# Layer 0 routing with the exponentials first and the modulations as products of raw weights; layer 1 with half of its expert tiles at constant addresses

### Which function is being tuned?

```python
# layer 0 routing feed-forward (T = 1024 tokens, D = 256, 512 experts)
queries = (hidden_states @ W_q).reshape(2, n, RETRIEVAL // 2)
routing = jnp.einsum('tnd,tdk->tnk', queries, keys)
scores2, idx2 = jax.lax.top_k(routing, TOP_K)              # TOP_K = 8
all_scores = (sx[:, :, None] + sy[:, None, :]).reshape(n, TOP_K * TOP_K)
scores, pk = jax.lax.top_k(all_scores, TOP_K)
ew = jnp.einsum('nh,nkh->nk', x, de)
ew = jax.nn.silu(ew) * jax.nn.softmax(scores, axis=-1)
experts_states = jnp.einsum('nk,nkh->nh', ew, ue).reshape(b, s, h)
...
# layer 1 feed-forward: 64 experts, 8 of them per token, inner width 96
order = jnp.argsort(flat_e)
xs = x[order // TOP_K]
gu = lax.ragged_dot(xs, jnp.swapaxes(gate_up_proj, 1, 2), group_sizes)
gate, up = jnp.split(gu, 2, axis=-1)
hact = jax.nn.silu(gate) * up
y = lax.ragged_dot(hact, jnp.swapaxes(down_proj, 1, 2), group_sizes)
out = jnp.zeros_like(x).at[tok].add(y * w[:, None])
```

### What was edited?

In layer 0's feed-forward, ScalarE makes all exponentials first and the eight silus after them, the weights get a buffer for each of the eight tiles, and TensorE does six inner products, the modulations (two accumulating products for each of 36 columns, on the weights as they were loaded, in place of one product on scaled and added weights), the first turn, the last two inner products and the other seven turns. VectorE finishes the modulations and gates only after all eight weight tiles are made. In layer 1's feed-forward every expert has one tile at a constant place (64 tiles); the 63 others follow in a list with owners, and the two kinds alternate. Placing the tokens takes three more VectorE operations.

```diff
@@ -149,8 +149,7 @@
         self.w_in = [k.shared(f"wmod_in{n}") for n in range(4)]
-        self.scaled, self.added, self.summed, self.copied = (
-            k.shared("mod_" + n) for n in ("scaled", "added", "summed", "copied"))
+        self.summed, self.copied = (k.shared("mod_" + n) for n in ("summed", "copied"))
 
@@ -161,26 +160,14 @@
 
-    def on_scalar(self, act, layers):
+    def on_tensor(self, pe, layers, bank):
+
         for n in layers:
-            act.wait_ge(self.w_in[n], 16)
-            for b in range(DB):
-                act.activation(self.w[n][:, b], self.w[n][:, b], ACT.Identity,
-                               scale=self.cs[:, n * DB + b:n * DB + b + 1]).then_inc(self.scaled, 1)
-
-    def add_blocks(self, eng, layers):
-        for n in layers:
-            w = self.w[n]
-            eng.wait_ge(self.scaled, DB * n)
-            eng.tensor_tensor(w[:, 0], w[:, 0], w[:, 1], ALU.add).then_inc(self.added, 1)
-
-    def on_tensor(self, pe, layers, bank):
-
-        for n in layers:
-            pe.wait_ge(self.added, n)
+            pe.wait_ge(self.w_in[n], 16)
             for j in range(6 * DB):
-                last = pe.matmul(self.k.bank[:, bank, n * 16 + j:n * 16 + j + 1], self.w[n][:, 0, tile(j)],
-                                 self.k.ones[:, 0:1], start=True, stop=True)
+                for b in range(DB):
+                    last = pe.matmul(self.k.bank[:, bank, n * 16 + j:n * 16 + j + 1], self.w[n][:, b, tile(j)],
+                                     self.cs[:, n * DB + b:n * DB + b + 1], start=(b == 0), stop=(b == DB - 1))
             last.then_inc(self.summed, 1)
@@ -1153,8 +1140,9 @@
 
-    INNER = [(e, 0, 6 + e % 2) for e in range(EB)] + [(e, 1, e) for e in range(EB)]
-    WT_BANKS = (4, 5, 4, 5, 4, 5, 6, 7)
+    INNER = [(n % EB, n // EB, bank) for n, bank in enumerate((6, 7, 0, 1, 2, 3, 6, 7))]
+    WT_BANKS = (4, 5, 0, 1, 2, 3, 4, 5)
+    MODS = 5
     with ExitStack() as outer:
@@ -1174,14 +1162,10 @@
             fe = sb("fe", [P, 2, E])
-            w = sb("w", [P, 2, E])
+            w = sb("w", [P, TT, E])
             later = range(1, 4)
...
             with nc.Block() as block:
-                @block.gpsimd
-                def _(pool):
-                    mods.add_blocks(pool, later)
-
                 @block.sync
@@ -1207,26 +1191,38 @@
                     last.then_inc(route_ready, 1)
-                    for n, (e, c, bank) in enumerate(INNER):
-                        if n in (2, 3):
-                            pe.wait_ge(s_act, n - 1)
+
+                    def inner_products(n):
+                        e, c, bank = INNER[n]
                         if bank == 2:
                             pe.wait_ge(route_copied, 1)
+                        if n >= 6:
+                            pe.wait_ge(s_act, n - 5)
                         for b in range(DB):
...
                         last.then_inc(s_ready, 1)
-                    pe.wait_ge(s_act, 4)
-                    mods.on_tensor(pe, later, 6)
-                    for t in range(TT):
+
+                    def turn_weights(t):
                         pe.wait_ge(weights_ready, t + 1)
-                        if WT_BANKS[t] < 6 and t >= 2:
-                            pe.wait_ge(s_gated, t - 1)
-                        elif t == 6:
+                        if t == 1:
                             pe.wait_ge(mods.copied, 1)
+                        elif 2 <= t < 6:
+                            pe.wait_ge(s_act, t + 1)
+                        elif t >= 6:
+                            pe.wait_ge(s_gated, t - 5)
                         for e in range(EB):
-                            last = pe.transpose(k.bank[:, WT_BANKS[t], tile(e)], w[:, t % 2, tile(e)], k.ident[:])
+                            last = pe.transpose(k.bank[:, WT_BANKS[t], tile(e)], w[:, t, tile(e)], k.ident[:])
                         last.then_inc(wt_ready, 1)
+
+                    for n in range(6):
+                        inner_products(n)
+                    mods.on_tensor(pe, later, MODS)
+                    turn_weights(0)
+                    for n in (6, 7):
+                        inner_products(n)
+                    for t in range(1, TT):
+                        turn_weights(t)
 
@@ -1242,11 +1238,6 @@
 
-                    act.preload_act_table(ACT.Silu)
-                    for n in range(4):
-                        inner(n)
-                    act.preload_act_table_set(EXP_LN)
-                    mods.on_scalar(act, later)
                     act.wait_ge(best_ready, 1)
@@ -1257,7 +1248,7 @@
                     act.preload_act_table(ACT.Silu)
-                    for n in range(4, 8):
+                    for n in range(8):
                         inner(n)
@@ -1308,20 +1299,15 @@
                         dve.wait_ge(sums_ready, t + 1)
-                        if t >= 2:
-                            dve.wait_ge(wt_ready, t - 1)
-                        wv = w[:, t % 2, :]
+                        wv = w[:, t, :]
                         step.link(dve, dve.scalar_tensor_tensor(wv, f[:, t % 2].rearrange("p i j -> p (i j)"),
...
                                           ).then_inc(weights_ready, 1)
-                        if 1 <= t <= 4:
-                            gate(t - 1)
-                        if t == 2:
-                            mods.finish(dve, later, 6)
-                    for t in range(4, TT):
+                    mods.finish(dve, later, MODS)
+                    for t in range(TT):
                         gate(t)
@@ -1618,6 +1604,8 @@
     END = (TILES + 1) * P
+    MORE = TILES - E
+    ORDER = [i // 2 + (E if i % 2 else 0) for i in range(2 * MORE)] + list(range(MORE, E))
     LOGITS, COUNTS, WT, EFF, PREFIX, TOTALS, LIST = 4, 5, 6, 4, 5, 6, 7
@@ -1662,6 +1650,7 @@
         base = sb("base", [P, E])
+        first_base = sb("first_base", [P, E])
         owner = sb("owner", [P, 1])
@@ -1702,7 +1691,7 @@
                     sp.wait_ge(s["y_copied"], i + 1)
-                    sp.dma_start(y_rows[tile(i)], yb[:, i % PUTS]).then_inc(y_stored[i % PUTS], 16)
+                    sp.dma_start(y_rows[tile(ORDER[i])], yb[:, i % PUTS]).then_inc(y_stored[i % PUTS], 16)
 
@@ -1718,6 +1707,8 @@
                 step.link(pool, pool.tensor_copy(tri[:], eff[:, 0:2].rearrange("p t e -> p (t e)")))
+                step.link(pool, pool.iota(first_base[:], pattern=[[-P, E]], base=END, channel_multiplier=0,
+                                          allow_small_or_imprecise_dtypes=True))
                 pool.sem_inc(s["made"], 1)
@@ -1738,7 +1729,7 @@
                     pool.indirect_dma_start(xg[:, i % GETS], None, table, bass.IndirectOffsetOnAxis(
-                        ap=listing[:, i:i + 1], axis=0)).then_inc(got[i % GETS], 16)
+                        ap=listing[:, ORDER[i]:ORDER[i] + 1], axis=0)).then_inc(got[i % GETS], 16)
                 for n in range(PUTS):
@@ -1810,7 +1801,14 @@
                 def load_owner(i):
-                    owner_reg[i] = pe.value_load(owner_of[0:1, i:i + 1], min_val=0, max_val=E - 1)
+                    if ORDER[i] >= E:
+                        at = ORDER[i] - E
+                        owner_reg[i] = pe.value_load(owner_of[0:1, at:at + 1], min_val=0, max_val=E - 1)
+
+                def of_owner(w, i):
+                    if ORDER[i] >= E:
+                        return w[:, bass.ds(owner_reg[i], 1)]
+                    return w[:, ORDER[i]:ORDER[i] + 1]
 
@@ -1818,7 +1816,7 @@
                         last = pe.matmul(k.bank[:, UP + i % 2, 0:2 * F], xt[:, i % 2, b],
-                                         up[:, bass.ds(owner_reg[i], 1), b, :], start=(b == 0), stop=(b == DB - 1))
+                                         of_owner(up, i)[:, :, b, :], start=(b == 0), stop=(b == DB - 1))
                     last.then_inc(s["up_ready"], 1)
@@ -1831,7 +1829,7 @@
                         pe.wait_ge(s["y_copied"], i - 1)
-                    pe.matmul(k.bank[:, Y + i % 2, 0:D], at[:, i % 2], experts.down[:, bass.ds(owner_reg.pop(i), 1), :],
+                    pe.matmul(k.bank[:, Y + i % 2, 0:D], at[:, i % 2], of_owner(experts.down, i),
                               start=True, stop=True).then_inc(s["y_ready"], 1)
@@ -1975,14 +1973,18 @@
                 dve.wait_ge(s["prefix_ready"], 1)
-                step.link(dve, dve.tensor_scalar(whole[:], k.bank[:, TOTALS, 0:E], P - 1.0, None, ALU.add))
+                step.link(dve, dve.tensor_scalar(whole[:], k.bank[:, TOTALS, 0:E], 1.0, -1.0, ALU.max, ALU.add))
                 step.link(dve, dve.tensor_scalar(whole[:], whole[:], 7, None, ALU.arith_shift_right))
...
                 step.link(dve, dve.tensor_tensor(base[:], end[:], tiles[:], ALU.subtract))
-                step.link(dve, dve.tensor_scalar(base[:], base[:], -float(P), float(END), ALU.mult, ALU.add))
-                step.link(dve, dve.tensor_tensor(p[:], over(base[:], TT), k.bank[:, PREFIX, :].rearrange(
```

(8 more changed lines are left out.)

### What did one profiled run look like?

One profiled execution on the slowest core, in us unless ns is written; L12 is line 12 of the kernel. 1 busy time (PEld: TensorE's weight loads), 2 busy tenths in 40 slices (PEclk: granted clock), 3 DMA queues, 4 the chain that ended last, 5 costly groups with the idle time before them and its releaser, 6 DMA issues. The chain is left out here.

```text
span 1752.6 us, 27171 instructions
## 1 busy us (share of the span) xinstructions
PE 1575.9 (90%) x8895; PEld 1250.1 (71%) x8896; DVE 991.2 (57%) x2336; ACT 825.5 (47%) x1787; POOL 379.9 (22%) x404
## 2 busy tenths in 40 slices
PE   8999996997639999888878987998999999999897
PEld 7677563875528888665635866876888988888665
DVE  4467235344555544322576353657777787777476
ACT  4677242433324555302675343446655656555443
POOL 3300020211066665574101211231000000000000
PEclk8999976998859999856999998999999999999899
DMA  3000120152615555433000115330000000000200
GB/s 132 13 13 1 61 93 10 45 124 47 251 69 162 169 170 167 127 105 115 1 0 14 41 37 133 89 103 20 19 1 18 18 18 18 2 16 0 48 0 24
DMA packets 56171, 109.34 MB, mean 62 GB/s; under 512 B 9937, under 2 KB 37457, under 8 KB 54458
## 3 DMA queue, kind: packets, MB, share of 16 engines
q1 hardware_dynamic: 45874, 82.10, 14.7%
q0 software_dynamic: 9168, 25.05, 5.0%
q10 hardware_dynamic: 1040, 1.05, 0.2%
HBM read 89.39 MB, written 18.78 MB: 62 GB/s over the span
## 5 line engine op out<-in xcount | busy, mean ns | idle before, releaser
L1740 POOL DMA_INDIRECT h_modulated<-l1f_rows,ln_rstd x127 | 120.3, 947 | 77.7 <-PE bank L1807 71.0
L2888 ACT ACTIVATE l_mem<-bank 128x129 f32<-128x129 f32 x240 | 66.5, 279 | 114.7 <-PE bank L2714 114.6
L2604 POOL COPY l_sg<-l_keys 128x512 f32<-128x512 f32 x32 | 24.6, 768 | 375.5 <-DVE l_keys L3001 375.5
L1820 PE MATMUL bank<-l1f_up,l1f_wt 128*128 x508 | 104.6, 329 | 0.0
L2714 PE MATMUL bank<-l_dr,l_nkt 128*128 128x129 f32 x480 | 100.0, 293 | 1.3 <-DVE l_dr L3046 0.7
L2726 PE MATMUL bank<-l_mem,l_sg 128*128 128x129 f32 x480 | 95.3, 289 | 1.9 <-ACT l_mem L2888 0.5
L2627 PE MATMUL bank<-h_modulated,l_wo 128*128 128x128 f32 x512 | 92.1, 283 | 0.6 <-DVE h_modulated L2985 0.6
L3046 DVE SCALAR_TENSOR_TENSOR l_dr<-bank,l_inv,l_v 128x128 f32<-128x128 f32 x240 | 84.3, 351 | 8.5
L1834 PE MATMUL bank<-l1f_down,ln_rstd 96*128 x254 | 87.4, 426 | 0.1
L1863 PE MATMUL bank<-l1f_wt,ln_square 128*128 128x128 f32 x256 | 69.9, 429 | 16.2 <-DMA ln_square<-l1f_y_rows,l1f_back_at 14.7
L342 ACT ACT_TABLE_LOAD x10 | 12.8, 1283 | 149.8 <-PEq L88 149.8
(11 more groups left out here) (617 smaller groups left out, 4373.9 us busy)
## 6 DMA issues: line engine op xcount, KB each, us to landing
l1f_y_rows<-h_modulated SPq DMA_DIRECT2D x127, 128.0 KB
l1f_up<-in_l1f_up SPq DMA_DIRECT2D x8, 1536.0 KB
l_w<-in_l_w SPq DMA_DIRECT2D x9, 768.0 KB, 4.4
l1f_down<-in_l1f_down SPq DMA_DIRECT2D x4, 1536.0 KB, 23.0
wmod<-in_wmod SPq DMA_DIRECT2D x3, 1536.0 KB, 11.4
l2e_w<-in_l2f_win SPq DMA_DIRECT2D x14, 256.0 KB, 2.8
l_w<-in_l_wqk SPq DMA_DIRECT2D x8, 256.0 KB, 2.8
l0m_w<-in_l0f_win SPq DMA_DIRECT2D x8, 256.0 KB, 2.7
```

Source lines behind the costliest of these rows:

```text
L1740: pool.indirect_dma_start(xg[:, i % GETS], None, table, bass.IndirectOffsetOnAxis(ap=listing[:, i:i + 1], axis=0)).then_inc(got[i % GETS], 16)
L1820: last = pe.matmul(k.bank[:, UP + i % 2, 0:2 * F], xt[:, i % 2, b], up[:, bass.ds(owner_reg[i], 1), b, :], start=(b == 0), stop=(b == DB - 1))
L2888: act.activation(mem[:, a, (n + 1) % 2, 0:W1], k.bank[:, MEM + a, 0:W1], ACT.Identity).then_inc(s["mem_copied"], 1)
```

### How long did it take before?

| | us |
|---|---|
| time, median of 3 runs (lowest, highest) | 1747.94 (1747.81, 1749.88) |
| the profiled execution's own time | 1754.33 |
| its span in the profile | 1752.6 |
| TensorE busy in the span | 1575.9 (90%) |
| layer 0 routing: VectorE has its best scores at | 235.2 |
| VectorE idle from there until ScalarE's first exponential is done | 15.71 |
| layer 0 inner products on TensorE, eight blocks in 32 matmul records | 229.82 to 246.8 |
| first six of the eight blocks end at about | 243.2 |
| layer 1, the 127 expert tiles on TensorE | 526.3 to about 724.5 |
| mean granted TensorE clock from 600 to 640 / from 250 to 285.8 | 1.00 / 0.50 |

### Did it help?

Faster: a run takes 1.3% less time than it did.

| | before | whole change |
|---|---|---|
| median, us (lowest, highest; runs) | 1747.88 (1746.48, 1749.88; 4) | 1726.27 (1722.13, 1727.50; 4) |
| ratio to before, 95% interval | | 0.9865 (0.9842 to 0.9888) |
| span of the profiled execution, us | 1752.6 | 1724.5 |
| start of layer 0's extra expert products (the stage after the routing), us | 285.86 | 278.62 |
| period of an expert tile in layer 1, from the activations' transposes, us | 1.550 | 1.414 |

By the medians the change takes 21.6 us off, 1.24%; the ratio, 0.9865, puts it at 1.35%, with an interval from 1.1 to 1.6%. In a second session the changed kernel took 1726.35 us (ratio 0.9855, 0.983 to 0.988). The profiled execution of before was 6 us above its median, so the two spans differ by more than the medians do.

The account below looks back on a forecast made before the run. TensorE was taken as the bound, by its modulation products in layer 0 and at 1.56 us per tile in layer 1. Layer 0 -3.5, constant tiles -8, placement +1.7 gave -9.8, so 1738 us, range 1725 to 1747.

Parts of the forecast that it names:

- Owner reads as the cause of the surplus: Layer 1 expert tiles: 0.157 us per tile beyond the array's time, put down to TensorE's sequencer reading owners and computing addresses.
- the array's own time: Layer 1 expert tile on TensorE: 0.65 us up records, 0.43 down product, three transposes at 0.11, 1.40 us in all.
- The 64 constant tiles drop that: I count 8: Layer 1: the 64 constant tiles lose the sequencer surplus, 10 us if all is recovered, counted as 8 us gained.
- side case: Layer 1: the slack also speeds up tiles that still read an owner, up to 8 us below 1738; no separate chance.
- 1.7 us for the longer placement of the tokens: Layer 1 placement: two more 128x512 operations of 0.69 us and small ones on the serial chain, 1.7 us more.
- the wait is handed from ScalarE to TensorE's doubled products: Layer 0 routing: 72 modulation products where 36 took 14.62 us now set the end, leaving 2.5 us gained.
- 2.5 up to the end of the routing: Layer 0: the last gate ends at 283 against 285.53, 2.5 us less.
- 1 from a warmer TensorE behind it: Stage after layer 0's routing: TensorE reaches it warmer, 1 us more gained.
- all terms behind the first six inner products: Layer 0: modulation products to 270.5, first turn 0.9, two inner products 5.6, seven turns about 5, last gate 0.7 us.

### Why the direction was right and the size was too small

The kernel went from 1747.9 to 1726.3 us; I had forecast 1738, a gain of 9.8. The measured time lies inside the range of 1725 to 1747 by little, and the gain, 21.6 us, is more than twice the one forecast. Layer 1 accounts for most of the difference: 6.3 us forecast, 15.5 measured. Layer 0 was forecast at 3.5 and measured at 6.6.

**The main cause: in layer 1, TensorE's sequencer bounded every expert tile, and taking its owner work out of every second tile frees them all.** Owner work is the read of the expert's number from the table and the three address computations made with it. With the layer 1 half alone the kernel took 1731.65 us against 1747.14, a gain of 15.5, and the period of a tile went from 1.550 us to 1.414. Times 126 that is 17 us, less some 1.7 us in the placement.

**Owner reads as the cause of the surplus: right.** The forecast set the array's own time at 1.40 us of 1.56 and put the rest down to the sequencer. With no owner read and no address computation at all a tile takes 1.413 us, with two reads in every tile 1.998, and that kernel took 1793.6 us. It isn't the reads alone: with one read in all 127 tiles and the address computations only where there is an owner, a tile takes 1.419 us. What was wrong is the price. The forecast counted 0.62 us of sequencer work in a tile, from the instructions' own durations; from start to start, the read and the three address computations take 1.06 us and the four semaphore waits the other 0.5, which is the whole tile.

**"The 64 constant tiles drop that: I count 8": this is the step that failed.** The gain was counted for the constant tiles alone. The sequencer runs ahead of the array, so what counts is its mean over neighbouring tiles: by the starts of its instructions 1.55 us in a tile with an owner and about 0.5 in a constant one, 1.0 in the mean, against 1.41 of the array. All 127 tiles became array-bound, which is 17 us. I had named this as a side case (the slack also speeds up the tiles that still read an owner, "up to 8 us below my number"), which would have given 1730; the likeliest case should have been built on it. The sequencer works through its instructions in order and ahead of the array, so what is taken from every second tile relieves both. The order of the tiles shows it: with the 64 constant ones first they take 1.415 us each and the 63 with owners 1.564, and the kernel takes 1736.95 us.

**1.7 us for the longer placement of the tokens: right.** VectorE's tile list began 7.5 us earlier than before where the stage had begun 9.2 us earlier (the attention's last residual sums start at 438.5 in place of 447.7, the first one-hot operation of the list at 487.0 in place of 494.5).

**Layer 0, "the wait is handed from ScalarE to TensorE's doubled products": right in kind, too small in size.** VectorE waits 14.6 us for the modulation products in the changed kernel. With half of these products left out the kernel took 1708.9 us, 17 us less, so the doubled products, which came with the change, bound it. With ScalarE scaling the weights before the exponentials, GpSimd adding them and one product a column, nothing is left out and the kernel took 1708.3 us.

The forecast had 3.5 us for layer 0: 2.5 up to the end of the routing and 1 from a warmer TensorE behind it. The layer 0 half alone gained 6.6 us, with an interval from 3.0 to 9.8, so the two can't be told apart by the times. In the changed kernel's trace all terms behind the first six inner products are shorter than I had summed: the modulation products are through at 268.1 and not at 270.5, the turn of the first weight tile takes 0.75 us for 0.9, the two inner products 4.5 for 5.6, the last turns and the gate 4.9 for 5.7. The next stage then starts 7.2 us earlier than before, and its extra products take 13.97 us (from 278.62) in place of 16.25 (from 285.86), which is 2.3 us and not 1. Some of this is luck of the execution: in two traces of kernels with the same layer 0, that stage starts at 282.7, as the forecast would have it. What decides when the clock rises and falls in an execution stays open.
